# Moving the additions of a rotary embedding from DVE to POOL, with new lists of turns for all engines

## What was changed

The four additions of each rotation move from DVE's program to POOL's, behind the four cosine products, with the same waits. ORDER is new for all four engines: DVE's list has 460 turns for 492, POOL's 194 for 162, those of ScalarE (514) and TensorE (670) are as long as before. Behind the turn of the first routing products ("c"), TensorE's list has 51 turns of a and b before and 69 after.

```diff
 ORDER = {
...
     "gpsimd": (
-        "ddddddddddddddddddddddadddaaadabbabbbbababaaaaaaababbaabbbbbbababbaaaaaaabbababbbbbabbaaaaaaabab"
-        "abbbbbbabbababcccccccccccccccccccccccccccccaccaccbccbccccccccccccc"),
+        "ddddddddddddddddddddddadddaadaaaaaababbbbbbbbabbaabaaaaaaaaabaaabbbbbbbbbbbbabbabaaababababaaaaab"
+        "abbbbbbbbabababbbbbbabbbbbbaaaaaabaaaaabaabaccccccccccccccccccacccccccccccccbcccacccacbbcccccccccc"
+        "cc"),
...
     "tensor": (
...
-        "aabbbbbbaabbbaabbbbababaaaaaababaaaaabbbcababbbbbbabbabababbbabababaabbabaabababbabbbbababbcbc"),
...
+        "bbaaaaaaaaabaabaaababbcababbaaabbbaaaaaaabbaaabbabaabbaaabbabaababbabaaababaaabababbbbababbcbc"),
...
@@ vector_program: rotate
                 v.tensor_tensor(c.rn[:, i, :].rearrange(images, i=NI), c.ps[:, i, 0:NT].rearrange(images, i=NI),
                                 img_bc(k.sin), ALU.mult).then_inc(c.sem["rope_sin"], 1)
-            for i in range(4):
-                yield
-                wait(v, c, it, "rope_cos", i + 1)
-                wait(v, c, it, "rope_sin", i + 1)
-                dst = c.qt[:, i, 0:NT] if i < 2 else c.rn[:, i, :]
-                v.tensor_tensor(dst, c.rc[:, i, :], c.rn[:, i, :], ALU.add).then_inc(c.sem["rope_sum"], 1)
@@ gpsimd_program
+        def rope_sum(c, it):
+            for i in range(4):
+                yield
+                wait(g, c, it, "rope_cos", i + 1)
+                wait(g, c, it, "rope_sin", i + 1)
+                dst = c.qt[:, i, 0:NT] if i < 2 else c.rn[:, i, :]
+                g.tensor_tensor(dst, c.rc[:, i, :], c.rn[:, i, :], ALU.add).then_inc(c.sem["rope_sum"], 1)
...
                     yield from rope_cos(c, it)
+                    yield from rope_sum(c, it)
```

More of the change, by code:

```diff
@@ L91 @@
     "vector": (
[L92 to L96, removed]
@@ L97 @@
-        "bccccccccccc"),
+        "dddddddddddddddddddddddddddddadddddaaaadaaababaabaabbbbabaaaababbaaabbaaabaaabbabbaabaaaabaabbbb"
+        "bbbbaabbabaabbbbbbaaabaaabaababbbbaaaababbbabbaaabbbbbbaabbabbbabaaababbbabaabaababbabbaaabbabab"
+        "aaaabaabbbbbbbbaaabaabaababbaabbaaabbbbbababaaaabbbbbababbbaabbaabbbabbabaaabbbabbabaababbabaaba"
+        "babbbbbbaaaaaabaababbbabbaabaabbbbaababaabbabbababbacbbccbbaacaabacbbbababaabcaabbbabbbaaababbca"
+        "babaabaabaabaaabbbacacaaaaaabacbaabaabbaabbaaaababbbaccbccccccccbccccccccccc"),
@@ L98 @@
     "gpsimd": (
-        "ddddddddddddddddddddddadddaaadabbabbbbababaaaaaaababbaabbbbbbababbaaaaaaabbababbbbbabbaaaaaaabab"
-        "abbbbbbabbababcccccccccccccccccccccccccccccaccaccbccbccccccccccccc"),
+        "ddddddddddddddddddddddadddaadaaaaaababbbbbbbbabbaabaaaaaaaaabaaabbbbbbbbbbbabbabaaababababaaaaab"
+        "abbbbbbbbabababbbbbbabbbbbbaaaaaabaaaaabaabaccccccccccccccccccacccccccccccccbcacccacbbcccccccccc"
+        "cc"),
     "scalar": (
-        "dddddddaaaaaaaaaaaaaaabaababbababaaabbabbbbbabbaaababbaabbaabaaababbbbbbbabbabbaaababbbaaaaaaaaa"
@@ L103 @@
[L103 to L107, removed]
-    "tensor": (
[L109 to L114, removed]
-        "aabbbbbbaabbbaabbbbababaaaaaababaaaaabbbcababbbbbbabbabababbbabababaabbabaabababbabbbbababbcbc"),
@@ new lines @@
+        "dddddddaaaaaaaaaaaaabaabababbbaaaababababbbbabbaabaabbaabbbaabaabababbbbbababbabaaabbababaaaaaaa"
+        "aaabaababbbabababbbbbbabaababbabaabbabbababaaaaababbabbbbbaababbababbbabbabbababbbabbabaaabaabba"
+        "babbbaaabbabbbbaaaaaabaabaabaaabbababbbabababbaaabbaabbbabbbabbaabaaabaabbbbbbbaabbaabbaababbabb"
+        "abbbaaabbbaabbabaababbbbabbaabaabaabbbaabaaaabbbbbbbbbbbbbabbaabababaaaaabaabbaaabbaababaababbba"
+        "bababbabababbabbabbcbaabbabbbbababaaaaabaabbabaabaaabbabbabbababaaaaaaaaaaaabbbbbbaabaaaaaabaabb"
@@ new lines @@
+        "aaabaabbbbaaabbbaaabbabaabbaabcbbc"),
+    "tensor": (
+        "dddddddddddddddddddddddddddaaaaaaaaaaaaaaaaaaababababbbaabbbabaaababaaabababbbbbbaaabaaabbabbbbb"
+        "aabbbbbbaababababbbbabbaaaaaaaaaaaabaaabaabbbaaabaababbababaabababbbbbbabaababababbaabaababbabab"
+        "bbaabbaaaaababbabbbbbbbbababaabbbababbaabbabababbabababbbbbbbabaabaaaabbbbabbabbbaaaaababaabbbaa"
+        "aabaaabaaabbbbabaabbabbaabababaaababaababbababbbbbabbbababaaaabaabbaabbbabbbbbababaabbabababbaba"
+        "bbabbbabaababbabababbbabbaaaaaabbbbbbbaaababaaaaabbbbbbababbbbababbbabbbbabbaababaababaaabaabbab"
+        "aababbbababaaabaabbabababaababbbbabbabbbababbabbabababbabaababbbababbbaababaaaaaabbbabaaababaaab"
+        "bbaaaaaaaaabaabaaababbcababbaaabbbaaaaaaabbaaabbabaabbaaabbabaababbabaaababaaabababbbbababbcbc"),
```

## What the kernel has to compute

```python
def _apply_rope(x, cos, sin):            # on q and k of the first attention
    xr = x.reshape(B, H, T, D // 2, 2)
    x0, x1 = (xr[..., 0], xr[..., 1])
    out = jnp.stack((x0 * c - x1 * s, x0 * s + x1 * c), axis=-1)
...
h = tokens(x)                            # 64 x 37 x 256
h = h + attn0(layernorm(h))              # rope, causal
h = h + ffn0(layernorm(h))               # ternary weights, conv, silu
h = h + attn1(layernorm(h))              # relative bias
h = h + experts(layernorm(h))            # top 2 of 16; experts adds its own input
```

## Baseline

| what | value |
|---|---|
| median of 3 runs | 1058.65 us (1055.55 to 1063.25) |
| the profiled execution's own time, and its span | 1064.15 us, 1062.4 us |
| PE, DVE, ACT, POOL busy | 844.6, 643.2, 486.5, 306.7 us |
| chain that ended last, by engine | PE 47%, DVE 20%, ACT 11%, POOL 7%, issue 6%, DMA 5% |
| PE busy, 400 to 500 us and 500 to 600 us | 92.09, 78.10 us |
| DVE busy, the same stretches | 66.73, 65.25 us |
| POOL busy, the same stretches | 23.71, 11.31 us |
| last scatter of the tags starts | 810.9 us |

### Profiler output for the unedited kernel

How to read it: one execution, slowest core, us unless ns; L and a number is a source line. 1 busy time by engine, 2 the same in 40 slices (tenths; PEclk the granted TensorE clock), 3 DMA queues, 4 the chain that set the end, 5 groups by cost and what they waited for, 6 DMA issues and landing times.

```text
span 1062.4 us, 18353 instructions
## 1 busy us (share of the span) xinstructions
PE 844.6 (79%) x6591; PEld 687.9 (65%) x6591; DVE 643.2 (61%) x1462; ACT 486.5 (46%) x1098; POOL 306.7 (29%) x374
## 2 busy tenths in 40 slices
PE   7695797678998678997868997677961798999990
PEld 5584565466776557775647775555741687999990
DVE  2588756874548685658675669787555232333334
ACT  1221445366546574747473654645520333444440
POOL 1344220102131102121001313012775353555540
PEclk9797896789889887999697998768975899999995
DMA  9631100000001000010000000000017885222227
GB/s 312 204 102 49 36 24 2 1 1 2 24 14 34 1 1 1 24 31 18 2 1 1 25 1 24 1 1 1 2 37 250 275 272 188 75 71 71 72 60 284
DMA packets 48564, 68.84 MB, mean 65 GB/s; under 512 B 9680, under 2 KB 37184, under 8 KB 48076
## 3 DMA queue, kind: packets, MB, share of 16 engines
q1 hardware_dynamic: 33949, 46.06, 13.6%
q0 software_dynamic: 6576, 13.79, 4.4%
q10 hardware_dynamic: 7950, 7.82, 2.3%
HBM read 50.67 MB, written 17.34 MB: 64 GB/s over the span
## 4 chain that ended last, share of the span: by engine, by line
PE 47%; DVE 20%; ACT 11%; POOL 7%; issue 6%; DMA 5%; ACTq 2%; SPq 0%; DVEq 0%; POOLq 0%
PE ps L1768 7%; PE ps L1781 7%; PE ps L1412 7%; PE ps L1492 4%; POOL tags_d L366 3%; PE ps L1509 3%; DMA mx<-xn_d,x_rows 3%; PE ps L1480 3%; ACT t_xh L1276 2%; ACTq L641 2%; PE ps L1467 2%; ACT t_region L1349 2%; ACT t_region L1353 2%; PE ps L1555 2%; PE ps L1445 2%
## 5 line engine op out<-in xcount | busy, mean ns | idle before, releaser
L1211 POOL TENSOR_TENSOR t_var<-t_mv,eps 99x3 f32<-99x3 f32 x32 | 7.0, 217 | 478.2 <-DVE t_mv L973 477.6
L1412 PE MATMUL ps<-t_xt,attn_w 128*128 128x296 f32 x384 | 120.4, 464 | 10.2 <-ACT t_region L1290 4.4
L1412 PEld LDWEIGHTS ps<-t_xt,attn_w 128*128 128x128 f32 x384 | 79.0, 215 | 40.5 <-issue 9.0
L1768 PE MATMUL ps<-mxt,mw 128*128 128x128 f32 x832 | 104.2, 280 | 0.0
L1768 PEld LDWEIGHTS ps<-mxt,mw 128*128 128x128 f32 x832 | 100.0, 197 | 0.1
L1781 PE MATMUL ps<-ew,mht 128*128 x416 | 98.4, 380 | 0.8 <-ACT mht L1803 0.8
L1492 PEld LDWEIGHTS ps<-t_v,t_pt 111*64 111x64 f32 (+1 forms) x1536 | 79.0, 136 | 21.6 <-issue 19.3
L1492 PE MATMUL ps<-t_v,t_pt 111*64 111x51 f32 (+3 forms) x1536 | 84.7, 225 | 4.2 <-ACT t_pt L1319 3.8
L1730 POOL DMA_INDIRECT weighted_d<-mo,to_rows x52 | 54.1, 1041 | 95.5 <-ACT mo L1811 93.2
L1803 ACT ACTIVATE mht<-ps,tile_b 128x128 f32<-128x128 f32 x208 | 59.2, 368 | 48.2 <-PE ps L1768 48.2
L1781 PEld LDWEIGHTS ps<-ew,mht 128*128 128x128 f32 x416 | 75.2, 191 | 9.0 <-issue 1.0
(11 more groups left out here) (249 smaller groups left out, 1793.2 us busy)
## 6 DMA issues: line engine op xcount, KB each, us to landing
ew<-in_W SPq DMA_DIRECT2D x32, 512.0 KB
x<-in_x SPq DMA_DIRECT2D x6, 1152.0 KB, 7.8
t_h_in<-tokens_d SPq DMA_DIRECT2D x8, 297.0 KB
xn_d<-t_xh SPq DMA_DIRECT2D x8, 297.0 KB
base<-base_d SPq DMA_DIRECT2D x1, 2368.0 KB, 12.5
ew<-weighted_d SPq DMA_DIRECT2D x8, 296.0 KB, 7.2
ew<-weighted_d ACTq DMA_DIRECT2D x8, 296.0 KB, 7.9
out<-base ACTq DMA_DIRECT2D x8, 296.0 KB, 6.9
```

The costliest lines, as they stand in the source:

```text
L1412: mm = t.matmul(c.ps[:, bank, 0:NT], w[:, which, i, P * f:P * f + P], c.xt[:, i, 0:NT], start=(i == 0), stop=(i == 1))
L1768: mm = t.matmul(c.ps[:, 1, P * m:P * m + P], c.w1[:, f, P * m:P * m + P], c.xt[:, f, :], start=(f == 0), stop=(f == 1))
```

## Measured

Slower: a run takes 0.63% more time than it did.

| | median us | ratio to the kernel before, 95% interval |
|---|---|---|
| before | 1059.9 | |
| changed | 1067.41 (1061.07 to 1073.97) | 1.0063 [1.0033, 1.0093] |
| before, in the two sessions of the experiments | 1060.46, 1061.08 | |
| changed, measured again in the second of these | 1065.81 (1061.88 to 1072.34) | 1.0041 [1.0019, 1.0064] |

The account below looks back on a forecast made before the run. No engine was taken to be at its limit; TensorE, busiest in the tower, loses time waiting for other engines. 1058.65 - 4 + 3 - 5 gave about 1053 us, 1039 to 1068 us in 8 of 10 cases.

Parts of the forecast that it names:

- Relief of DVE: Tower: DVE loses 32 additions, 16.2 us of busy time; as it isn't full, only 4 us of the end is won.
- The longer rotation: Tower's eight rotations: POOL's additions end each 1.3 us later; the other context covers most of 10 us, so 3 us lost.
- The new lists: End of tower: 34 scatters ahead of context a's last norm lie under more TensorE turns; about 5 us of stall goes.
- The way to a slower kernel: Rotation's 10 us land whole, TensorE's turns being fixed behind it; five more scatters, 6 us, hold last norm: about 1075 us.

## Looking back

### Why the prediction was wrong

The forecast was 1053 us: 4 us won by relieving DVE, 3 us lost by the longer rotation, 5 us won by the new lists of turns. The measured kernel is 0.4 to 0.6% slower than before. The main cause is that the additions on POOL cost DVE more than they spare it: in the changed kernel DVE stands idle 13.4 us for POOL's sums ahead of the spreading of the keys, and the spreading takes 33.5 us for 26.6, together 20.3 us for the 16.2 us of additions that DVE gave up. About 2 us of the longer spreading come with the new lists, which took 32.4 us for it with the additions on DVE, where the kernel before took 30.3 (80 to 830 us). The new lists brought nothing to set against that: with the same lists, DVE's time from the first sine product to the end of the key spreading, summed over the eight rotations, was 60.7 us with the additions on DVE and 64.4 us in the changed kernel, 3.7 us more.

POOL's adding time is not hidden by the other context's work. With the old lists and the additions on POOL the kernel took 1068.9 us (1.0070). With 24 of the 32 additions cut from 811 to 265 ns, and turns and signals the same, it took 1055.47 us (0.9934): the 13.1 us taken from POOL came back as 14.4 us of the whole.

- **Relief of DVE, 4 us.** Right in kind and mis-sized: with the additions off DVE and most of POOL's cut short, the kernel was 0.66% faster, 7 us, although DVE still waited 8.7 us for POOL. The rotations themselves took 48.2 us for 48.9, so most of the 7 us lie elsewhere in the tower; where, the runs don't show. What DVE gives up is worth having; it is paid back twice on POOL.
- **The longer rotation, 3 us.** This is the step that failed. Four additions do take about as long as forecast: 3.2 us on POOL for 2.0 us on DVE (16.2 us in eight rotations; the forecast's 1.8 us gave all four the 456 ns of the keys' additions). That the other context covers most of it does not hold: DVE takes its turns in fixed order, so while it waits for POOL's sums it does nothing for the other context either. With the additions moved and the old lists kept it stood idle 17.0 us there, more than the 16.2 us that it had saved. The forecast also left out that the two engines hold each other up. From DVE's first sine product to the end of its key spreading, the eight rotations took 48.9 us before and 58.0 us in that kernel (summed from the timelines), 9.1 us more, and the kernel was 8.4 us longer (1068.9 for 1060.46). Of the 9.1 us, 4.5 are a later start of the spreading and 4.6 a longer spreading: in three rotations the first of its four instructions took 2.06 us for 0.52, each begun just behind the start of a 1.8 us addition on POOL. With the short additions the rotations took 48.2 us, 9.8 us less and most of the 14.4; as the spreading was only 1.2 us shorter than with the long ones, the difference is in the main waiting. With only the queries' additions moved, no wait for POOL was left ahead of the spreading of the keys, and the kernel was still 0.31% slower: DVE's remaining additions, beside POOL's, went from 456 to 1083 ns on average. No run moved POOL's bias addition away from the spreading, so the price of that meeting alone is read from the trace and not shown by a run.
- **The new lists, 5 us.** The gain did not come. With the new lists and the additions back on DVE the kernel took 1062.63 us, 1.0028 [1.0006, 1.0051] of before, about 3 us slower; by the ratios that is about half of what the changed kernel lost, but the intervals are too wide for a division. TensorE did get more work beside the scatters of the tags (9.28 us busy in the 10 us from 770 us, where it had 7.02). But the last layer norms stand behind POOL's list, not TensorE's: with 32 scatters (the forecast had miscounted 34) and two bias additions of 1.82 us ahead of it, it took 45.6 us from the first scatter to context a's norm where it had taken 38.1. In one profiled execution the scatters started 6 us earlier, and the norm came at 780.52 us for 778.93 and the last scatter at 811.0 for 810.9; in another they started no earlier, and the norm came at 786.36 us and the last scatter at 816.9. Work put under a serial list did not shorten the list. Where the 3 us go is open. The longer end is one candidate, the granted clock of TensorE another: it was 0.859 on average with these lists and 0.863 in the kernel before beside it, and a line through 41 executions of the kernel before gives 6.6 us more for each 0.01 less. By this estimate the clock goes with 2 to 3 us, and at equal clock the new lists with the additions on DVE are level with before, while the changed kernel is still 3 to 5 us slower. No run shows why the clock was lower.
- **The way to a slower kernel** that the forecast named, the rotation's 10 us on the path whole and 6 us for more scatters, about 1075 us, came nearest in its first half: with the old lists the move cost 8.4 us. Its route was another: the forecast had TensorE's turns held up behind the rotation, and the rows show DVE's waiting and stretched instructions. The scatters' part came as 7.6 us more between the first scatter and the norm, of which an earlier start gave back 6 us in one profiled execution and 0.3 in the other.

The stretched instructions fit what the Trainium skill states in "SBUF — State Buffer", section "Who interferes with whom": a DVE instruction with two SBUF inputs contends with a GpSimd instruction that reads SBUF, and one in a two-port mode, as `tensor_scalar` can be, contends with GpSimd too; there, whichever issues first has the shared pair of ports for its whole instruction, and the other blocks. The traces agree: beside POOL's 1.81 us addition four key spreadings took 3.37 us for 1.82, and the sine products, of which one input comes from PSUM, stayed at 449 to 468 ns in the changed kernel. The Trainium skill's "GPSIMD Engine Reference", section "3.1 Elementwise — side-by-side cycle accounting", has an fp32 add of 2048 elements 1.96 times as long on GpSimd; here, with 296, it was 811 against 456 ns, 1.78 times.

### What to carry to other kernels

An operation moved to an idle engine is not free for that: count what the move does to the engine that waits, its idle time in its fixed list and the instructions that get longer beside the moved work, and not only the moved busy time. Before splitting elementwise work between DVE and POOL, look whether the pieces that then run side by side both read SBUF; with the queries' additions on POOL, the 16 left on DVE took 16.7 us where all 32 had taken 16.2. More work for another engine beside a list that holds up the end did not shorten that list here (45.6 us from the first scatter to the norm, for 38.1); taking entries out ahead of the one that is waited for is the next thing to try, and no run did.

### What the hardware showed that was not expected

- POOL additions that no other engine waited for, 32 of them and about 28 us in all, made the kernel 17.5 us slower (1080.1 against 1062.63 us), with DVE's additions at 751 and 851 ns on average for 641 and 458 without them.
- One and the same kernel had executions from 1061.07 to 1073.97 us. In two profiled ones the granted clock of TensorE from 600 to 660 us was 1.00 and 0.83, and they took 1061.68 and 1070.63 us. A difference of half a per cent can't be read from one profile each.
